# Four tile numbers packed into one word: register loads in the edge phase of a graph layer

### What does this kernel compute?

```python
xl = (x @ W).reshape(n, H, C)
a_src = jnp.einsum('nhc,hc->nh', xl, att_src)
a_dst = jnp.einsum('nhc,hc->nh', xl, att_dst)
logits = jax.nn.leaky_relu(a_src[src] + a_dst[dst], NEG_SLOPE)
seg_max = jax.ops.segment_max(logits, dst, num_segments=n)
ex = jnp.exp(logits - seg_max[dst])
denom = jax.ops.segment_sum(ex, dst, num_segments=n)
alpha = ex / denom[dst]
msgs = xl[src] * alpha[:, :, None]
out = jax.ops.segment_sum(msgs, dst, num_segments=n).reshape(n, H * C) + bias
```

### What was edited?

In front, VectorE builds a small matrix of powers of 64 from the identity, one product of TensorE packs the tile numbers of each quad into one word, and the table that reaches `pair_tile` has one word for a quad (straddling quads keep four words of their own). In the edge phase VectorE loads five words at the start of a turn (the last quad of the turn before and the four of this one) and TensorE four; each tile number is then taken out of its word by a shift and a mask in registers. The load that VectorE made before its last two adds is gone.

```diff
+QUAD_WORDS = PC * P // 4
+TILE_BITS = 6
-            pair_tile = sa("pair_tile", [1, PC * P], I32)
+            pair_tile = sa("pair_tile", [1, QUAD_WORDS + 4 * EXTRAS], I32)
...
+            dve.wait_ge(s_ident, 1)
+            quarter = ident[:].rearrange("p (q k) -> p q k", k=4)
+            for k in range(1, 4):
+                link(V.scalar_tensor_tensor(out=pack[:], in0=quarter[:, :, k], scalar=float(1 << TILE_BITS * k),
+                                            in1=quarter[:, :, 0] if k == 1 else pack[:], op0=ALU.mult, op1=ALU.add))
...
+                elif t == 3:
+                    dve.wait_ge(s_counts, 1)
+                    V.tensor_copy(packed[:], bank[7][0:P // 4, 0:PC]).then_inc(s_node, 1)
...
+                if t == 1:
+                    pe.wait_ge(s_node, 1)
+                    nc.tensor.matmul(bank[7][0:P // 4, 0:PC], pack[:], tile_f[:], start=True, stop=True).then_inc(s_counts, 1)
...
-        def tiles_of(which, at, n=8):
+        def words_of(which, at, n, most):
 
             _, values = nc.values_load_multi_w_load_instructions(
-                pair_tile[0:1, ds(at, n)], engines=(which,), min_val=0, max_val=T - 1,
-                skip_runtime_bounds_check_because="pair_tables clamps the tiles")
+                pair_tile[0:1, ds(at, n)], engines=(which,), min_val=0, max_val=most,
+                skip_runtime_bounds_check_because="the tables in front clamp the tiles")
             return values
+
+        def packed_of(which, at, n):
+
+            return words_of(which, at, n, sum(T - 1 << TILE_BITS * k for k in range(4)))
+
+        def shared_tiles(which, q):
+
+            return words_of(which, QUAD_WORDS + q.column - GR_COLUMNS, 4, T - 1)
+
+        def tile_in(word, k):
+
+            at = word if k == 0 else word >> TILE_BITS * k
+            return nc.s_assert_within(at if k == 3 else at & (1 << TILE_BITS) - 1, 0, T - 1,
+                                      skip_runtime_bounds_check_because="the tables in front clamp the tiles")
...
+                shared = None
                 for p, u in enumerate(slots(special, last)):
                     q = quad(i, shift, special, last, p)
                     first = kind == "self loops" and p == 0
-                    if u in (0, 2):
-                        at = 0 if first else 2
-                        tiles = tiles_of(DVE, 0 if first else i * (4 * U) + (4 * u - 2))
-                        held, own = tiles[0:2], tiles[at:at + 2]
-                    elif u == U:
-                        apart_tiles = tiles_of(DVE, q.column, 4)
-                        held, own = tiles[at + 2:at + 4], apart_tiles[0:2]
-                    else:
-                        held = apart_tiles[2:4] if special and u == 3 else tiles[at + 2:at + 4]
-                        own = tiles[at + 4:at + 6]
+                    if u == 0:
+                        words = packed_of(DVE, i * U if first else i * U - 1, U if first else U + 1)
+                        held, words = (None, words) if first else ([words[0]] * 4, words[1:])
+                    if u == U:
+                        shared = shared_tiles(DVE, q)
+                    own = shared if u == U else [words[u]] * 4
...
                         if not first:
-                            add(q.number - 1, m, held[m - 2])
+                            add(q.number - 1, m, tile(held, m))
...
-                            add(q.number, 0, own[0])
+                            add(q.number, 0, tile(own, 0))
...
-                    add(q.number, 1, own[1])
+                    add(q.number, 1, tile(own, 1))
+                    held = own
                     if u < U:
                         side(kind, j, u)
                 if last:
-                    tiles = tiles_of(DVE, (QUADS - 1) * 4)
                     for m in (2, 3):
-                        add(QUADS + EXTRAS - 1, m, tiles[m])
+                        add(QUADS + EXTRAS - 1, m, tile(held, m))
...
                     q = quad(i, shift, special, last, p)
+                    if u == 0:
+                        words = packed_of(PE, i * U + 2, U)
                     if ahead(last, p, 2):
                         after = quad(i, shift, special, last, p + 2)
                         if after.slot == U:
-                            after_tiles = tiles_of(PE, after.column, 4)
-                        elif after.slot % 2 == 0:
-                            tiles = tiles_of(PE, after.column)
-                            after_tiles = tiles[0:4]
+                            after_tiles = shared_tiles(PE, after)
                         else:
-                            after_tiles = tiles[4:8]
+                            after_tiles = [tile_in(words[(after.slot + 2) % U], k) for k in range(4)]
```

More of the change, by code:

```diff
@@ L150, in front @@
         tile_f = sb("tile_f", [P, PC])
-        tile_n = sb("tile_n", [P, PC], I32)
+        pack = sb("pack", [P, P // 4])
+        packed = sb("packed", [P // 4, PC], I32)
         tile_node = sb("tile_node", [P, PC])
@@ L268, in _ @@
                         table = pair_tile[0:1, :]
[L269 to L272, removed]
+                        sp.dma_start(table, pair_dram.rearrange("(a j) -> a j", a=1)).then_inc(s_table, 16)
                 if s == 1:
-                    sp.wait_ge(s_node, 1)
-                    sp.dma_start(pair_dram[0:PC * P].rearrange("(c p) -> p c", p=P), tile_n[:]).then_inc(s_list, 16)
+                    sp.wait_ge(s_node, 2)
+                    sp.dma_start(pair_dram[0:QUAD_WORDS].rearrange("(c p) -> p c", p=P // 4), packed[:]).then_inc(s_list, 16)
                 elif s == 4:
                     sp.wait_ge(s_half, 1)
-                    sp.dma_start(pair_dram[PC * P:].rearrange("(r j) -> r j", j=2), piece_i[0:HALF_X, :]
+                    sp.dma_start(pair_dram[QUAD_WORDS:].rearrange("(r j) -> r j", j=2), piece_i[0:HALF_X, :]
                                  ).then_inc(s_list, 16)
-            sp.wait_ge(s_table, 32)
+            sp.wait_ge(s_table, 16)
         @block.gpsimd
@@ L358, in tile_numbers @@
                 link(V.tensor_scalar(tile_f[:], tile_f[:], float(T - 1), None, ALU.min))
-                V.tensor_copy(tile_n[:], tile_f[:])
                 V.tensor_scalar(tile_node[:], tile_f[:], float(P), None, ALU.mult).then_inc(s_node, 1)
@@ L374, in boundary_pieces @@
                 if step == 0:
-                    dve.wait_ge(s_counts, 1)
+                    dve.wait_ge(s_counts, 2)
                     V.tensor_copy(counts[h, :, :], bank[7][h, 0:4].rearrange("p (e j) -> p e j", e=2)
@@ L523, in chunk @@
                     pe.wait_ge(s_srcf, 4)
+                    pe.wait_ge(s_node, 2)
                 else:
@@ L1204, in turn, with tile @@
                     first = kind == "self loops" and p == 0
-                    if u in (0, 2):
-                        at = 0 if first else 2
-                        tiles = tiles_of(DVE, 0 if first else i * (4 * U) + (4 * u - 2))
-                        held, own = tiles[0:2], tiles[at:at + 2]
-                    elif u == U:
-                        apart_tiles = tiles_of(DVE, q.column, 4)
-                        held, own = tiles[at + 2:at + 4], apart_tiles[0:2]
-                    else:
-                        held = apart_tiles[2:4] if special and u == 3 else tiles[at + 2:at + 4]
-                        own = tiles[at + 4:at + 6]
+                    if u == 0:
[4 more added lines that the diff above has]
+                    own = shared if u == U else [words[u]] * 4
+                    def tile(of, m):
+                        return of[m] if of is shared else tile_in(of[m], m)
                     def add_last(m):
                         if not first:
-                            add(q.number - 1, m, held[m - 2])
+                            add(q.number - 1, m, tile(held, m))
                     def between(n):
@@ L1361, in sums @@
                                  stop=True).then_inc(s_sum, 1)
-            first = tiles_of(PE, 0)
+            first = packed_of(PE, 0, 2)
             pe.wait_ge(s_lmax, 1)
@@ L1371, in _ @@
             pe.wait_ge(s_bound, 1)
-            node_rows(start_quad(0), first[0:4])
+            node_rows(start_quad(0), [tile_in(first[0], k) for k in range(4)])
             transposes(start_quad(2))
-            node_rows(start_quad(1), first[4:8])
+            node_rows(start_quad(1), [tile_in(first[1], k) for k in range(4)])
             def turn(i, kind, j, shift, special, last=False):
@@ L1979 @@
     xl_dram = nc.dram_tensor("xl_dram", (N, ROW), F32, kind="Internal").ap()
-    pair_dram = nc.dram_tensor("pair_dram", (PC * P + 4 * EXTRAS,), I32, kind="Internal").ap()
+    pair_dram = nc.dram_tensor("pair_dram", (QUAD_WORDS + 4 * EXTRAS,), I32, kind="Internal").ap()
     extra_dram = nc.dram_tensor("extra_dram", (HALF_X * GE,), I32, kind="Internal").ap()
```

### Where does the old version spend its time?

How to read it: one execution, slowest core, us unless ns; L and a number is a source line. 1 busy time by engine, 2 the same in 40 slices (tenths; PEclk the granted TensorE clock), 3 DMA queues, 4 the chain that set the end, 5 groups by cost and what they waited for, 6 DMA issues and landing times. The chain is left out here.

```text
span 2520.9 us, 62615 instructions
## 1 busy us (share of the span) xinstructions
PE 2170.9 (86%) x12255; PEld 1753.2 (70%) x12256; DVE 1779.6 (71%) x5258; ACT 1509.7 (60%) x4517; POOL 1667.6 (66%) x1813
## 2 busy tenths in 40 slices
PE   5889999889889888988888898889888884589998
PEld 5666666666667666777777777667666662579997
DVE  7676766767677777766666666777777778855665
ACT  4656766767565655566666666665666562255553
POOL 5667777777776767777777777777777775532220
PEclk9789999999998998899999999998999996589999
DMA  6434444444443434343334344444444440010001
GB/s 188 127 104 123 123 122 122 125 126 122 113 110 102 110 102 109 107 108 109 108 106 111 104 110 110 126 122 118 120 122 120 122 119 24 1 43 15 30 16 44
DMA packets 124404, 254.73 MB, mean 101 GB/s; under 512 B 33418, under 2 KB 73639, under 8 KB 124200
## 3 DMA queue, kind: packets, MB, share of 16 engines
q0 software_dynamic: 75200, 211.53, 30.9%
q1 hardware_dynamic: 35440, 27.99, 3.8%
q10 hardware_dynamic: 13560, 13.07, 1.7%
HBM read 239.45 MB, written 13.02 MB: 100 GB/s over the span
## 5 line engine op out<-in xcount | busy, mean ns | idle before, releaser
L831 POOL DMA_INDIRECT ed_rows<-xl_dram,ed_idx x1564 | 1484.6, 949 | 522.4 <-issue 442.7
L1360 PE MATMUL bank<-ed_rows,ed_hot 128*128 128x264 f32 x3224 | 1025.8, 439 | 217.7 <-DVE acc L1167 214.2
L1360 PEld LDWEIGHTS bank<-ed_rows,ed_hot 128*128 128x128 f32 x3224 | 564.6, 203 | 419.1 <-DVE acc L1167 257.0
L1167 DVE TENSOR_TENSOR acc<-acc,bank 128x264 f32 x1612 | 688.4, 427 | 177.6 <-PE bank L1360 127.4
L1161 DVE TENSOR_TENSOR ed_rows<-ed_rows,bank 128x512 f32<-128x512 f32 (+1 forms) x806 | 543.9, 675 | 334.3 <-issue 254.9
L948 ACT COPY ed_hotT<-bank 128x512 f32<-128x512 f32 x403 | 236.2, 586 | 640.9 <-PE bank L1331 633.7
L961 ACT ACTIVATE ed_apart<-iota_row,dst_loc 128x128 f32<-128x128 f32 x1612 | 515.3, 394 | 3.6
L1349 PEld LDWEIGHTS bank<-node_logit,ed_hotT 128*128 128x128 f32 x3224 | 411.8, 197 | 126.2 <-issue 118.6
L1349 PE MATMUL bank<-node_logit,ed_hotT 128*128 x3224 | 429.8, 266 | 5.1 <-DVE ed_rows L1161 0.4
L1331 PE MATMUL bank<-ident,ed_hot 128*128 128x128 f32 x1612 | 272.5, 297 | 13.7 <-ACT ed_hot L965 13.6
L1331 PEld LDWEIGHTS bank<-ident,ed_hot 128*128 128x128 f32 x1612 | 222.9, 155 | 79.8 <-ACT ed_hot L965 25.8
(11 more groups left out here) (266 smaller groups left out, 1920.2 us busy)
## 6 DMA issues: line engine op xcount, KB each, us to landing
ed_rows<-xl_dram SPq DMA_DIRECT2D x3072, 1.0 KB
ed_rows<-xl_dram,ed_idx POOLq DMA_INDIRECT x1564
ed_key_exp<-in_x ACTq DMA_DIRECT2D x47, 256.0 KB
xl_dram<-acc SPq DMA_DIRECT2D x6, 924.0 KB
out<-ex_res SPq DMA_DIRECT2D x6, 896.0 KB
fr_xin<-in_x SPq DMA_DIRECT2D x5, 896.0 KB, 7.3
ex_w_in<-in_L_ffn_W SPq DMA_DIRECT2D x2, 512.0 KB, 4.0
ex_res<-in_L_ffn_W SPq DMA_DIRECT2D x2, 512.0 KB, 5.8
```

The costliest lines, as they stand in the source:

```text
L831: nc.gpsimd.indirect_dma_start(out=rows[:, m, :], out_offset=None, in_=xl_dram, in_offset=bass.IndirectOffsetOnAxis(ap=idx[:, m:m + 1], ax ...
L1167: V.tensor_tensor(into, into, bank[m % 2][:, 0:ROW], ALU.add).then_inc(s_added, 1)
L1360: nc.tensor.matmul(bank[m % 2][:, 0:ROW], hot[:, q.ring % U, m, :], rows_of(q)[:, row, :], start=True, stop=True).then_inc(s_sum, 1)
```

### How fast was the old version?

| | us |
|---|---|
| median of 3 runs | 2518.26 (2516.26 to 2521.64) |
| the profiled execution | 2522.67 |
| its span | 2520.9 |
| PE busy | 2170.9 (86%) |
| DVE busy | 1779.6 (71%) |
| POOL busy | 1667.6 (66%) |
| ACT busy | 1509.7 (60%) |
| idle of DVE before `scale` (L1161), whole span | 334.3, of it "issue" 254.9 |
| idle of PE before `sums` (L1360), whole span | 217.7, of it for the adds of DVE 214.2 |
| idle of DVE before `add` (L1167), whole span | 177.6, of it for PE 127.4 |
| idle of POOL before the gathers (L831), whole span | 522.4 |

### Faster or slower?

Run time went down by 1.2%.

The changed kernel takes 2490.12 us (median of 4 runs, 2488.48 to 2500.99) against 2519.95 us before (4 runs, 2516.26 to 2522.7). The ratio is 0.9884, 95% interval 0.9864 to 0.9903, so it is 1.2% faster. The profiled execution took 2488.48 us with a span of 2486.7 us, 34.2 us less than the span before.

The account below looks back on a forecast made before the run. GpSimd's gathers, 1.25 us apart, were taken to bound the edge phase, leaving about 39 us of waiting. Gains of 26 us there and 3 us at the end gave 2518 - 29 = 2489 us, range 2476 to 2508 us.

Parts of the forecast that it names:

- main step: Edge phase: VectorE stands still 1.95 and 1.45 us a turn for eight-word loads; removing them closes most gaps between gathers.
- one step about the added work: Edge phase: of 24 added shifts and masks a turn on each of VectorE and TensorE, most run while the instruction before executes.
- two small terms: Outside the gathers' stretch: the front changes by under 1 us, and the end of the phase gains 3 us.
- The bound by the gathers: Edge phase: gathers 1.25 us apart fill about 1958 of 1997 us and allow no turn under 20 us; about 39 us is waiting.
- The sum: Edge phase: 26 of the 39 us of gather waiting is gained, since some gaps belong to stretches with a low TensorE clock.
- 2.3 us a turn: Edge phase: VectorE's gain from five words once a turn, 225 us over 98 turns, where gathers leave 0.4 us a turn.
- the way to the other side that the forecast named: Edge phase: register arithmetic stands behind the waits and costs more than the loads did; near 2530 us, slower 0.05.
- TensorE's fewer loads: Edge phase: TensorE loads four words instead of sixteen; no gain in us was given.
- The front: Before the edge phase: the time changes by under 1 us.
- The end: End of the edge phase: 3 us gained, where the last eight-word load before the last two adds goes.

### Why was the prediction right?

The time forecast was 2489 us (2476 to 2508) and 2490.12 us was measured. Its main step held; one step about the added work failed, and two small terms were mis-sized.

**Main cause: VectorE's register loads, of which only what the gathers allowed could be gained.** Before, VectorE stood still for 1.95 and 1.45 us in every turn of 20 us while it loaded eight words; TensorE waited for its adds, and GpSimd, which may refill a slot of the ring only after TensorE's sums, left gaps. The loads themselves took 1.85 us for eight words twice a turn, and take 1.19 us for five words once. The idle time before VectorE's `scale` fell from 334.3 to 181.1 us, and what GpSimd's gathers waited for TensorE's sums, beyond the 0.30 us that stands before every gather, from some 26 to some 12 us. Among kernels that carry both the packed and the unpacked table, packing the numbers for VectorE alone brought 2531.69 us to 2492.06 us.

**The clock.** TensorE's mean granted clock rose with it, from 0.922 to 0.940 in the profiled executions. It is not the whole gain: the two executions of the kernel before with the highest clocks, 0.937 and 0.934, took 2508.61 and 2507.87 us, and the changed kernel's execution with the lowest, 0.929, took 2500.99 us. How much of the gain came by way of the clock, and whether the clock rose because TensorE waited less, was not separated.

**The bound by the gathers held.** The forecast read 1564 gathers 1.25 us apart as 1958 us of the 1997 us between first and last, leaving 39 us to gain whatever VectorE saves. (1563 steps of 1.25 us are 1954 us, so by its own rows 43 us were left.) With no tile number loaded or unpacked at all, the gathers still took 1955.4 us and the kernel 2476.31 us, while VectorE waited 427.6 us for gathered rows; against the 1996.8 us before that leaves 41.4 us. The Trainium skill says in "Perfetto Trace Analysis", section "DMA Instruction — SWDGE (GPSIMD)", that the profile's interval of such an instruction ends when its descriptors are made and not when the data has moved; the trace agrees, as GpSimd shows 0.95 us for each gather, and VectorE waits for the rows after it: 1.48 us at the end of the phase before, with the last gather started 3.6 us earlier. The gathers are a limit although GpSimd's busy time is just 66% of the span.

**The sum: 26 us of the 39 us, measured 26.9 us.** The size came out close, but by way of a step that failed. The forecast gave VectorE 2.3 us a turn. Measured, its idle time before `scale` fell by 153.2 us and that before its adds rose by 57.6 us, together 95.6 us or 1.0 us a turn, while its wait for gathered rows rose from 58.2 to 111.7 us.

**The step that failed: that most of the 24 shifts and masks a turn would run while the instruction before executes.** They show. VectorE stops 0.15 to 0.27 us before an add whose tile number needs a shift and a mask. The idle time before the adds in which it waits for nothing that the profile shows rose from 1.7 to 124.7 us (1.3 us a turn), so that of about 1.6 us a turn gained before `scale` a good part is given back. On TensorE they stand between the products of `node_rows`, eight of which take up to 1.28 us at the full clock where they took up to 1.06, in all 499.2 us instead of 429.8. With both tables in the kernel, TensorE loading its sixteen words again and VectorE packed, it took 2492.06 us against 2499.58 us with both packed; with VectorE's loads put back and TensorE packed it took 2566.97 us, 35.3 us more than with both engines' loads put back. So the way to the other side that the forecast named, packing that costs more than it saves, is real for TensorE. It did not decide the outcome, as packing for VectorE gained 39.6 us. TensorE's fewer loads, listed as if they might help, saved next to nothing: its load of eight words took 0.59 us and its load of four packed words 1.00 us, so 1.18 us a turn became 1.00. How TensorE's cost divides between the arithmetic and this longer load was not measured.

**The front: under 1 us forecast, 5.8 us measured between the two profiles.** The step left out that the store of 1664 single words stands ahead of a load of x in the same queue. In the trace before, SyncE needs 4.95 us to issue the two loads of x behind it, in the trace after 1.77 us, and 8.08 us with that store put back; VectorE's wait for x near 55 us is 3.46, none and 7.93 us in the three, and the first gather starts at 92.4, 86.6 and 95.1 us. How much of the 5.8 us is the change is not settled: the kernel that loads no tile number in the edge phase has the same front as the changed one and had its first gather at 89.6 us. With the store alone moved behind the loads of x, the kernel before took 2519.19 us against 2520.54, and its first gather started at 91.6 us.

**The end: 3 us forecast, 1.5 us measured** from the last gather to the end of the span. From the last gather to VectorE's first work of the next phase it was 2.3 us (14.5 to 12.2), with the last eight-word load gone.

Together 34.2 us in the profiled pair and 29.8 us in the medians, where 29 us was forecast. The middle part of another execution with the edge phase of before took 1990.5 us and not 1996.8, and 3.7 us of the 26.9 us lie in the gathers' own busy time (1484.6 and 1480.9 us), which that execution did not need either (1480.3 us). So the agreement of 26.9 with 26 is partly luck.

### What carries over to other kernels?

Look for an engine with a fixed cadence before adding up what a change saves: steps times cadence against the length of the phase gives the most that can be gained, and an engine at 66% busy can be the one. Register loads and register arithmetic are invisible in busy time and stand in the idle time called "issue" before the next instruction; the view of the table that is loaded, or of the line, lists them as rows of the sequencer with their durations. Trade one for the other on each engine by itself, as packing paid on VectorE and cost on TensorE. A store of many single words was charged here to whatever stands behind it in its queue, so make it smaller rather than move it.

### What did the runs show of the hardware?

- A load of eight words stops VectorE for 1.95 us where nothing covers it, five words for 0.99 to 1.38 us. The loads themselves took 1847 and 1187 ns, that is 231 and 237 ns a word. On TensorE a load of four packed words took 1003 ns, 251 ns a word, but a load of eight took 592 ns, 74 ns a word; why is open. The Trainium skill gives about 200 ns a register for register loads, there for the runtime's own loads from HBM, in "Runtime: NRT & Kernel Launch", section "Instruction fetch mechanics"; VectorE's loads and TensorE's of four words agree roughly, TensorE's of eight do not.
- A shift and a mask before an add show as 0.15 to 0.27 us of idle time on VectorE; before the adds that need one operation the stop was mostly absent or up to 0.16 us. One such operation is a row of 45 ns on VectorE's sequencer and of 36 ns on TensorE's. Between TensorE's small products six operations a quad add up to 0.22 us to eight products (1.06 to 1.28 us), 0.17 us on average.
- The same eight words took 1847 ns to load from the first line of a table and from the second line of a two-line one.
- With 1664 words in a store of single words, issuing two loads of x behind it took SyncE 4.95 us; with 416 words 1.77 us. The DMA engines moved 22 GB/s at 45 to 50 us before, at a busy share of 0.50, and 88 GB/s after, at 0.85.
- Where nearly nothing else held them up, 1563 steps from one gather to the next took 1.251 us each on average, 0.95 us of it busy.
